# Bias products of the last expert moved into its first layer, its scale placed behind the next statistics, and a first expert without gathers

**Profiler page.** How to read it: one execution, slowest core, us unless ns; L and a number is a source line. 1 busy time by engine, 2 the same in 40 slices (tenths; PEclk the granted TensorE clock), 3 DMA queues, 4 the chain that set the end, 5 groups by cost and what they waited for, 6 DMA issues and landing times.

```text
span 935.0 us, 19398 instructions
## 1 busy us (share of the span) xinstructions
PE 890.7 (95%) x7317; PEld 502.7 (54%) x7317; DVE 636.2 (68%) x1191; ACT 731.2 (78%) x894; POOL 497.4 (53%) x412
## 2 busy tenths in 40 slices
PE   8899998999999999999999999999589999999994
PEld 6334343434334434434443433333489999998993
DVE  5678555556886745888665577527557877888776
ACT  6688977897797899779779879898365788777863
POOL 5478344245475645646664454442443656656564
PEclk9899999999999999999999999999899999999998
DMA  5724494442446245253432525522274345544311
GB/s 175 172 91 158 143 313 183 144 165 99 142 151 228 100 146 195 94 196 137 162 115 103 191 97 169 200 70 78 77 256 146 125 137 170 175 144 139 115 61 56
DMA packets 62712, 136.06 MB, mean 146 GB/s; under 512 B 10606, under 2 KB 31446, under 8 KB 62480
## 3 DMA queue, kind: packets, MB, share of 16 engines
q1 hardware_dynamic: 41936, 72.88, 24.0%
q0 software_dynamic: 20672, 61.83, 18.9%
HBM read 69.85 MB, written 62.35 MB: 141 GB/s over the span
## 4 chain that ended last, share of the span: by engine, by line
PE 74%; DVE 12%; DMA 5%; issue 4%; POOL 2%; ACT 2%; SPq 1%; DVEq 0%; POOLq 0%
PE opsum L1021 22%; PE spsum L997 21%; PE hp L1687 12%; PE yp L1653 5%; PE misc L853 3%; PE misc L896 3%; PE yp L1663 2%; PE misc L866 2%; DVE oden L1408 2%; DMA stacks<-split_scratch 2%; DMA out<-eo,add_idx 2%; DVE emb L1207 1%; PE misc L857 1%; POOL others L1577 1%; PE tp L1641 1%
## 5 line engine op out<-in xcount | busy, mean ns | idle before, releaser
L793 ACT ACTIVATE prob<-spsum 128x1024 f32<-128x1024 f32 x512 | 492.9, 1022 | 97.7 <-PE spsum L997 93.6
L1021 PE MATMUL opsum<-prob,val 128*17 128x512 f32 x2048 | 271.2, 599 | 4.2 <-DVE oraw L1400 3.4
L997 PE MATMUL spsum<-stacks 32*128 32x512 f32 x1536 | 135.3, 428 | 4.4 <-DMA stacks<-split_scratch 2.7
L997 PEld LDWEIGHTS spsum<-stacks 32*128 32x128 f32 x1536 | 73.5, 184 | 119.8 <-ACT prob L793 68.5
L997 PE MATMUL spsum<-area_q 32*128 32x512 f32 x1536 | 133.8, 428 | 0.8 <-ACT prob L793 0.7
L997 PEld LDWEIGHTS spsum<-area_q 32*128 32x128 f32 x1536 | 73.5, 184 | 112.8 <-ACT prob L793 59.4
L1408 DVE RECIPROCAL oden<-oden 128x256 f32<-128x256 f32 x62 | 108.7, 1753 | 2.1
L672 POOL TENSOR_TENSOR onorm<-oraw,oden 128x512 f32<-128x512 f32 x31 | 42.1, 1358 | 101.7 <-DVE oden L1408 101.6
L586 POOL TENSOR_TENSOR area_s<-emb,area_s 128x1024 fp32r<-128x1024 f32 x28 | 66.6, 2380 | 50.8 <-DVE area_s L1215 50.8
L584 POOL TENSOR_TENSOR square<-raw 128x512 bf16<-128x512 f32 x28 | 53.9, 1926 | 58.7 <-DVE raw L1195 58.6
L1021 PEld LDWEIGHTS opsum<-prob,val 128*17 128x17 f32 x2048 | 36.2, 95 | 90.4 <-ACT prob L793 46.6
(11 more groups left out here) (257 smaller groups left out, 1405.7 us busy)
## 6 DMA issues: line engine op xcount, KB each, us to landing
split_scratch<-area_s POOLq DMA_DIRECT2D x56, 512.0 KB, 3.9
area_k<-in_w SPq DMA_DIRECT2D x16, 1024.0 KB
area_q<-split_scratch SPq DMA_DIRECT2D x28, 512.0 KB
stacks<-split_scratch SPq DMA_DIRECT2D x24, 512.0 KB
dispatched<-last_rows POOLq DMA_DIRECT2D x1, 5300.0 KB, 24.8
rows<-dispatched SPq DMA_DIRECT2D x7, 662.5 KB
aT<-onorm SPq DMA_DIRECT2D x124, 32.0 KB
staged<-in_xT SPq DMA_DIRECT2D x7, 512.0 KB, 4.7
```

Of the source, the lines that this page charges most:

```text
L793: act.activation(prob[u % NPB][:], spsum[u % NSB][:].rearrange("p a n -> p (a n)"), ACT.Exp, scale=HD ** -0.5).then_inc(s_exp, 1)
L997: ins = pe.matmul(spsum[u % NSB][:, j % 2, :], kst[par][rows, a, P * kt:P * (kt + 1)], qst[par][rows, b, cols], start=i == 0, stop=i == 2 ...
L1021: ins = pe.matmul(opsum[32 * j:32 * j + HD + 1, :], val[b % 2][:, kt, h0 + j, :], prob[(2 * s + j // 2) % NPB][:, HALF * (j % 2):HALF * (j ...
```

**Starting point.**

| | us |
|---|---|
| median of three runs | 932.77 (929.34 to 932.77) |
| the profiled execution, its time | 936.76 |
| its span | 935.0 |
| PE, ACT, DVE, POOL busy | 890.7, 731.2, 636.2, 497.4 |
| first layer of the last expert ends (TensorE) | 907.34 |
| last store to the output is issued (GpSimd) | 930.66 |

**Computes.**

```python
gates = softmax(x @ router_w + router_b)                       # best 2 of 8 experts, 640 slots each
h   = gelu(einsum("ecd,edh->ech", buf, w1) + b1[:, None, :])   # 256 -> 1024
out = einsum("ech,ehd->ecd", h, w2) + b2[:, None, :]           # 1024 -> 256
y   = einsum("ned,ne->nd", out[e_idx, pos], gates * valid)     # back to the tokens
x   = layernorm(x + y)                                         # (x - mean) / sqrt(var + eps)
```

**Modification.** In the last expert the bias products of tiles 0 to 2 are formed during the last three parts of the first layer, those of tiles 3 and 4 behind the statistics of tiles 0 and 1. The scale of a tile is formed behind the statistics of the next tile, in three small operations instead of four; the last tile is normalised by VectorE in one operation instead of by ScalarE, and its store waits for that (`s_tail`). ScalarE takes the guess of tile t before it normalises tile t - 1. In the first expert the sums are read from the dispatched rows instead of being gathered, so the load into that buffer for the third expert waits for the second expert's index. The block ends without the drain of GpSimd.

```diff
-        block = ctx.enter_context(nc.Block())
+        block = ctx.enter_context(nc.Block(no_gpsimd_drain=True))
...
-                    sp.wait_ge(s_index, e - 1)
+                    sp.wait_ge(s_index, max(e - 1, 2))
...
-                pool.wait_ge(s_final, ST * e + t + 1)
+                if e == LAST and t == ST - 1:
+                    pool.wait_ge(s_tail, 1)
+                else:
+                    pool.wait_ge(s_final, ST * e + t + 1)
...
-                for t in range(ST):
+                for t in range(ST if e else 0):
                     pool.wait_ge(s_h, HK * e + 3 + t)
                     gather_sums(e, t)
...
                 rstd_guess(LAST + t, LAST, slice(t, t + 1))
-                normalise(LAST + t, LAST, (t,))
+                if t:
+                    normalise(LAST + t - 1, LAST, (t - 1,))
...
+            def finish_tile(e, t):
+
+                n, T = LAST + t, slice(t, t + 1)
+                v, guess, w, rstd, shift = (lnt[e % 2][:, i, T] for i in (0, 2, 3, 4, 5))
+                dve.wait_ge(s_rstd, n + 1)
+                link(dve.scalar_tensor_tensor(w, guess, guess, v, ALU.mult, ALU.mult))
+                link(dve.tensor_scalar(w, w, -0.5, 1.5, ALU.mult, ALU.add))
+                link(dve.tensor_tensor(rstd, guess, w, ALU.mult))
+                if t < ST - 1:
+                    dve.scalar_tensor_tensor(shift, mv[e % 2][:, t, 0:1], -1.0, rstd, ALU.mult, ALU.mult
+                                             ).then_inc(s_shift, 1)
+                else:
+                    dve.tensor_scalar(eo[e % 2][:, t, :], eo[e % 2][:, t, :], mv[e % 2][:, t, 0:1], rstd,
+                                      ALU.subtract, ALU.mult).then_inc(s_tail, 1)
...
-                dve.wait_ge(s_gather[t], 16 * (e + 1))
-                link(dve.scalar_tensor_tensor(others[:, t, :], b2[:, e, :], g, others[:, t, :], ALU.mult, ALU.add))
+                if e:
+                    dve.wait_ge(s_gather[t], 16 * e)
+                sums = others[:, t, :] if e else rows[0][:, t, 0:DIM]
+                link(dve.scalar_tensor_tensor(others[:, t, :], b2[:, e, :], g, sums, ALU.mult, ALU.add))
...
+                    if e == LAST and m >= HK - 3:
+                        prepare(e, m - (HK - 3))
                 if e:
                     tell_variances(e - 1, e - 1, slice(0, ST))
...
-                    prepare(e, t)
+                    if e < LAST:
+                        prepare(e, t)
                     if e and t == 0:
                         scale_and_shift(e - 1, e - 1, slice(0, ST))
-                    if e == LAST and t:
-                        scale_and_shift(LAST + t - 1, e, slice(t - 1, t))
                     add_own(e, t)
...
                         tell_variances(LAST + t, e, slice(t, t + 1))
-            scale_and_shift(LAST + ST - 1, LAST, slice(ST - 1, ST))
+                        if t + 3 < ST:
+                            prepare(e, t + 3)
+                        if t:
+                            finish_tile(e, t - 1)
+            finish_tile(LAST, ST - 1)
```

More of the change, by code:

```diff
@@ L1528, in experts @@
         s_var, s_rstd, s_shift, s_final = sem("s_var2"), sem("s_rstd2"), sem("s_shift"), sem("s_final")
+        s_tail = sem("s_tail")
         s_chain, s_actchain = sem("s_chain2"), sem("s_actchain2")
-        block = ctx.enter_context(nc.Block())
+        block = ctx.enter_context(nc.Block(no_gpsimd_drain=True))
         def turned_bank(n):
```

**Predicted.** TensorE was taken to set the pace for nearly all the span, VectorE the last 25 us, GpSimd's last stores the end. 932.77 - 2.2 (last store) - 0.5 (drain) = 930.1 us, 8 times in 10 between 927.2 and 932.9.

**Outcome.** New time over old: 0.9966, so close to no change.

| | before | after |
|---|---|---|
| median, us | 932.11 | 929.12 |
| ratio, 95% interval | | 0.9966 (0.9952 to 0.998) |
| the profiled execution: span, us | 935.0 | 928.2 |
| second layer of the last expert starts (TensorE) | 907.17 | 904.09 |
| last store issued, behind that start | 930.66 - 907.17 = 23.49 | 925.39 - 904.09 = 21.30 |

The kernel became 3.0 us faster, with an interval of about 1.9 to 4.5 us. Of the 6.8 us between the two spans, 3.08 lie ahead of the last expert's second layer, where the two executions had run apart before the experts even began (the first expert's products started at 685.54 and at 682.55); an unchanged kernel moves by as much from one execution to the next. So all that follows is measured from the start of the last expert's second layer on TensorE.

What follows compares the result with a forecast made beforehand.

Steps and rivals of the forecast that it cites:

- 2.2 us from the last store: End of last expert: last store issued near 928.5 instead of 930.66 us, 2.2 us gained.
- VectorE sets the pace of the last expert and tile 4 starts 2.4 us earlier: Last 25 us: VectorE sets the pace; tile 4 starts near 923.1 instead of 925.48 us.
- tile 0 would start 0.5 us later: Last expert: third early bias product stands before the previous expert's variances, starting tile 0 about 0.5 us later.
- three bias products of 0.48 us and 0.2 us a tile for the shorter scale, less 0.5 us: Last expert: three 0.48 us products leave the loop, Newton step saves about 0.2 us a tile, tile 0 starts later.
- GpSimd's last two stores then set the end: End: tile 3's store starts near 927.2, about 0.9 us after scaling; the last 1.28 us behind it, near 928.5.
- the prediction's 926.3: Last expert, second layer: the time in us near which tile 3 is scaled.
- each bias product out of the loop is 0.48 us of a tile: Last expert's VectorE loop: the bias product is 0.48 us of a tile's 3.28 us.
- the five gathers dropped from the first expert are worth nothing: First expert: TensorE and issue hold the chain of waits, so the dropped gathers are hidden and gain nothing.
- the pause might return: Before the last stores: the earlier 3.12 us pause returns behind tile 3, gaining nothing there; at worst 933.5 us.
- the drain is worth 0.5 us: Behind the last store: leaving out GpSimd's drain gains 0.5 us.

**Why the prediction was right in its sum and wrong in some of its steps.**

The prediction was 930.1 us, 2.7 us below the median then known: 2.2 us from the last store, 0.5 us from the drain, nothing from the gathers. Measured were 929.12 us, 3.0 us below (ratio 0.9966, 0.9952 to 0.998).

The main cause of the gain is at the end of the last expert. Counted from the start of its second layer, the last store is issued 2.19 us earlier (21.30 us instead of 23.49), and the missing drain takes 1.53 us off what comes behind it. The earlier store has two causes that bring next to nothing one without the other: the new order makes tile 4 ready earlier, and without the five gathers GpSimd no longer pauses ahead of its last two stores.

- **That VectorE sets the pace of the last expert and tile 4 starts 2.4 us earlier** was right in its size: it started 15.89 us behind the start of the second layer instead of 18.31. The estimate that tile 0 would start 0.5 us later was near the mark (0.36 us). But the terms named for it (three bias products of 0.48 us and 0.2 us a tile for the shorter scale, less 0.5 us) come to 1.9 us at most. The largest part was none of them: the step from tile 0 to tile 1 fell from 3.71 to 2.42 us, with a bias product still in it, because the scale of tile 0 had moved behind the statistics of tile 1. With the scale alone moved, that step was the same 2.42 us (903.11 to 905.53).

- **That GpSimd's last two stores then set the end** was right: tile 3 was scaled 19.23 us behind the start (the prediction's 926.3 is 19.1 on this count), its store followed 0.79 us later, and the last store 1.28 us behind that.

- **That each bias product out of the loop is 0.48 us of a tile** was a wrong reading of the step. With the bias products alone moved, the last store came at 24.14 us, later than the 23.49 of before: the product had filled the time in which VectorE waits for ScalarE's guess of the reciprocal root, and that wait grew from 1.4 to 3.0 us. The scale behind the next tile's statistics is what hides the wait: alone it made tile 4 ready 2.0 us earlier. Only with it does a bias product taken out shorten a step (3.14 us with one in it, 2.61 without).

- **That the five gathers dropped from the first expert are worth nothing** was the step that failed. Near the gathers it held: the first expert took 29.51 us before and 29.30 after. But with the whole change and the gathers put back, the last store came at 23.69 us, and all of the 2.2 us were gone. Two limits of nearly the same size stood at the end. With the gathers in, GpSimd starts the store of tile 3 3.18 us behind that tile's scaling instead of 0.79, and the last one 1.28 us behind it; tile 3 itself is not ready earlier with the change (19.23 us instead of 19.03). Without the gathers this pause is gone there, and tile 4 is the limit: in the old order it is ready at 22.3 us, in the new one at 19.55. So without the new order the missing gathers brought 0.15 us (23.34), without the missing gathers the new order brought nothing (23.69), and together they brought 2.19.

- **That the pause might return** was named in the prediction as the way to gain nothing at the last store, and the run with the gathers put back showed just that. But its 2.2 us counted the pause as gone without a reason, and it did not see that the change itself, by dropping the gathers, decides on it. That this term came out is luck.

- **That the drain is worth 0.5 us** was too small a term. Left out alone it took the end from 4.34 to 2.84 us behind the last store; the drain itself took 1.46 us. In the changed program it is worth far more: with the whole change and the drain put back, the drain took 9.06 us, the end came 11.93 us behind the last store instead of 2.81, and the time rose to 1.0078 of before. So without the gathers the drain costs 9.1 us, and with them 1.5; a program that drops the gathers and keeps the drain is 0.8% slower than the one before.

That the sum came so near is luck as well: the term for the drain was 1.0 us short, and the medians moved 0.7 us less than the 3.72 us between the two traces.

What the pause belongs to was followed a little further. Ten plain wait instructions of GpSimd in place of the gathers did not bring it back (last store at 21.29 us), and 24 of them ahead of the gathers did not move it (23.69 us). With four of the five gathers put back into the whole change it moved from the store of tile 3 to that of tile 4. So, as far as these runs go, it keeps to a count of what GpSimd has sent, and stands ahead of its 267th transfer here. Whether transfers or their packets are counted stays open: the five gathers dropped took 240 packets of the software queue with them (20672 before, 20432 after), 48 each. No instruction packet moved in the pause either: from 925.6 to 929.4 in the kernel before, the transfers show 48 packets of the software queue and none of an instruction queue. The Trainium skill, page "Runtime: NRT & Kernel Launch", section "Instruction fetch mechanics", says that an engine's instructions come in blocks of 256 and that crossing into the next is mostly hidden; by that rule a pause would keep to a place in the stream, and the two runs with plain instructions show that this one does not. The Trainium skill, page "DMA: Bandwidth & Descriptors", section "SWDGE vs HWDGE vs iDMA", says that for a transfer issued from GpSimd one of its own cores computes the descriptors and appends them to rings in SBUF. Work on such rings that falls due after a number of transfers would fit the pause and the longer drain, but no run here shows the rings. That the pause and the drain do the same work is only a thought: the pause adds 2.4 us to a store, the drain grows by 7.6 us, and no run tells whether the drain grows for want of the pause or of the gathers.

**What to carry to other kernels.**

A small operation that stands just where an engine waits for another one costs nothing there, as the bias product here; move the wait first (here: the scale behind the next tile's statistics), and then the operation. A wait that the chain gives only as issue, with no engine named, is a cost like any other: ask what it hangs on before counting a gain behind it, and where the end of a program hangs on GpSimd's transfers, count all the transfers it issues, also those far away. Parts of a change that look separate should each be taken out of the whole once, not only tried alone: here the parts alone would have been thrown away, all but the drain (0.9981, 0.9961 to 1.0).

**What the runs showed that was not expected.**

- GpSimd started the store of tile 3 3.18 or 3.19 us behind that tile's scaling in all six profiled kernels that had all five gathers, and 0.79 or 0.80 us behind it in all five that had four or none.
- The drain of GpSimd at the end took 1.46 us in the kernel before, which has the pause, and 9.06 us in both kernels that kept it and had dropped the gathers (11.85 and 11.93 us from the last store to the end, 2.8 without the drain). No transfer and no other engine's instruction stands in the records of those 9 us.
